# A transformer layer on eight cores: another order of the attention part's work, sines on GpSimd, five row slots

### Which function is being tuned?

```python
xn = layernorm(x)                                   # 16384 x 2048
def attn(x):                                        # H=16 heads, KH=4, HD=128, window 512
    xn2 = x * rsqrt(mean(x*x) + 1e-6) * ln_w
    q, k, v = xn2 @ wq, xn2 @ wk, xn2 @ wv
    q, k = rotate(q, cos, sin), rotate(k, cos, sin)
    # each 512 queries see their own and the previous 512 keys, band 0 <= delta <= 512
    return softmax(where(valid, q @ k.T / sqrt(128), min)) @ v @ wo
def ffn(x):                                         # inner width 8192, int8 weights
    return ((silu(x @ w_gate * s_gate) * (x @ w_up * s_up)) @ w_down) * s_down
x + attn(xn) * silu(ffn(xn))
```

### What was edited?

- A q head's 16 matmuls run in pieces of 5, 5 and 6 in three of four steps, where it was 8 and 8 in two of four.
- The other bank goes by a table (`LATE`, `EARLY`, `f1_at`). `W` tiles of blocks 1 and 2 take one step each (steps 4 to 35), K, V and q of the next group are spread over steps 36 to 63 (they were in 41 to 60).
- K tiles 1 to 3 and the second half of V of group 1 move from the prologue into steps 0 to 11 of block 0. The scores of block 0 wait for K head by head. In the prologue, each chunk's K or V tiles stand ahead of its transposes.
- The sine product and the sum of the rotation go from VectorE to GpSimd.
- `srow` has five slots instead of three. The first two q weight slices have buffers of their own (`qearly`), and in the last projection two of four slices go through `qring`, the first two loaded in block 3.
- xnT is loaded in four pieces of 128 tokens, the first four at steps 8, 14, 20 and 26 of block 3 (it was one load at step 6).

```diff
+NSR = 5
+Q_PART = {0: (0, 5), 1: (5, 10), 2: (10, 16)}
+EARLY = {0: ("K", 1, 1, 0), 1: ("K", 1, 1, 1), 3: ("K", 1, 2, 0), 4: ("K", 1, 2, 1),
+         6: ("V", 1, 4), 7: ("V", 1, 5), 8: ("V", 1, 6), 9: ("V", 1, 7),
+         10: ("K", 1, 3, 0), 11: ("K", 1, 3, 1)}
+LATE = {36: ("V", 0), 37: ("V", 1), 38: ("K", 0, 0), 39: ("K", 0, 1), 41: ("V", 2),
...
 def q_at(b, s):
-    return (s // 4 + 2, s % 4) if b < 4 and s % 4 < 2 and s // 4 < 14 else None
+    return (s // 4 + 2, s % 4) if 0 <= b < 4 and s % 4 < 3 and s // 4 < 14 else None
+def f1_at(b, s):
+    if b == 0 and s in EARLY:
+        return EARLY[s]
+    if 0 <= b < 3 and s in LATE:
+        return LATE[s][:1] + (b + 2,) + LATE[s][1:]
+    if b in (1, 2) and 4 <= s < 36:
+        return "W", b - 1, s - 4
+    if b == 3 and s >= 4 and 32 * (s - 4) // 60 != 32 * (s - 3) // 60:
+        return "W", 2, 32 * (s - 4) // 60
+    return None
...
@@ scores
-            if i == 0:
+            if i == 0 and b > 0:
                 pe.wait_ge(rot_done, ROPE_NO["K", b + 1, 3] + 1)
+            if i % 16 == 0 and b == 0:
+                pe.wait_ge(rot_done, max(ROPE_NO["K", 0, hkv], ROPE_NO["K", 1, hkv]) + 1)
...
@@ tensor, prologue
-        for kc in range(4):
-            k_tile(1, kc, 0)
-            k_tile(1, kc, 1)
-        for t in range(8):
+        k_tile(1, 0, 0)
+        k_tile(1, 0, 1)
+        for t in range(4):
             v_tile(1, t)
...
@@ vector
-            if w >= 3:
-                v.wait_ge(s_stored[w % 3], 16 * (w // 3))
+            if w >= NSR:
+                v.wait_ge(s_stored[w % NSR], 16 * (w // NSR))
...
@@ sync
-            sp.dma_start(out=xnT_sl[:], in_=xn_dram[512 * tch:512 * (tch + 1), :],
+            t0 = 512 * tch + 128 * c
+            sp.dma_start(out=xnT_sl[:, :, 128 * c:128 * (c + 1)], in_=xn_dram[t0:t0 + 128, :],
                          transpose=True).then_inc(xnT_landed, 16)
...
-            if b == 3 and s == 6:
-                load_xnT(0)
+            if b == 3 and s in (8, 14, 20, 26):
+                load_xnT(0, (s - 8) // 6)
...
@@ gpsimd
+        def rotate_sin(key):
+            kind, g, h = key
+            r = ROPE_NO[key]
+            dst = kT[:, h, 512 * g:512 * (g + 1)] if kind == "K" else qa_sb[g % 2][:, h, :]
+            if r >= 1:
+                gp.wait_ge(rot_done, r)
+            gp.wait_ge(swap_done, 2 * r + 2)
+            gp.wait_ge(rope_landed[g % 2], 16 * (g // 2 + 1))
+            gp.tensor_tensor(t2_sb[:], qs_sb[r % 2][:], rope_sb[g % 2][:, 1, :],
+                             ALU.mult).then_inc(ropemul_done, 1)
+            gp.wait_ge(ropemul_done, r + 1)
+            gp.wait_ge(fill_free[BANK[key]], TURN[key] + 1)
+            gp.tensor_tensor(dst, t2_sb[:], t3_sb[:], ALU.add).then_inc(rot_done, 1)
...
+        def load_w3(j):
+            if j % 4 >= 2:
+                load_o(ORING["W", 3, j])
+                return
+            if j < 2:
+                wait_used("Q", 4, 6 + j)
+            else:
+                wait_used("W", 3, j - 4)
+            gp.dma_start(out=qring[j % 2][:], in_=wo_in[j]).then_inc(qring_landed[j % 2], 16)
...
+            if b == 3 and s == 47:
+                load_w3(0)
+            if b == 3 and s == 55:
+                load_w3(1)
```

More of the change, by code:

```diff
@@ L28 @@
 NWD = 6
-def q_at(b, s):
-    return (s // 4 + 2, s % 4) if b < 4 and s % 4 < 2 and s // 4 < 14 else None
[L35 to L43, removed]
+NSR = 5
+Q_PART = {0: (0, 5), 1: (5, 10), 2: (10, 16)}
+HALF = {0: (0, 8), 1: (8, 16)}
+EARLY = {0: ("K", 1, 1, 0), 1: ("K", 1, 1, 1), 3: ("K", 1, 2, 0), 4: ("K", 1, 2, 1),
+         6: ("V", 1, 4), 7: ("V", 1, 5), 8: ("V", 1, 6), 9: ("V", 1, 7),
+         10: ("K", 1, 3, 0), 11: ("K", 1, 3, 1)}
+LATE = {36: ("V", 0), 37: ("V", 1), 38: ("K", 0, 0), 39: ("K", 0, 1), 41: ("V", 2),
[3 rows of a table added]
+def q_at(b, s):
+    return (s // 4 + 2, s % 4) if 0 <= b < 4 and s % 4 < 3 and s // 4 < 14 else None
[9 more added lines that the diff above has]
+    return None
 def ln_at(b, s):
@@ L51, in tr_batch, with rotated_at @@
     return 2 * ch + half
+def rotated_at(b, s):
+    if q_at(b, s) and q_at(b, s)[1] == 2:
+        return "Q", b + 1, q_at(b, s)[0]
+    item = f1_at(b, s)
+    if item and item[0] in "KQ" and item[3] == 1:
+        return item[:3]
+    return None
 ROPE_NO = {}
@@ L73, in number_tiles @@
         ORING["V", 1, j] = len(ORING)
-    for g in range(2):
-        for kc in range(4):
-            roped(("K", g, kc), kc % 2)
-        for t in range(8):
-            bank_user(("V", g, t), t % 2)
+    for kc in range(4):
+        roped(("K", 0, kc), kc % 2)
+    for t in range(8):
+        bank_user(("V", 0, t), t % 2)
+    roped(("K", 1, 0), 0)
+    for t in range(4):
+        bank_user(("V", 1, t), (t + 1) % 2)
     for h in range(2):
-        roped(("Q", 1, h), h)
+        roped(("Q", 1, h), (h + 1) % 2)
     for b in range(4):
         for s in range(64):
-            if q_at(b, s) and q_at(b, s)[1] == 1:
+            if q_at(b, s) and q_at(b, s)[1] == 2:
                 roped(("Q", b + 1, q_at(b, s)[0]), 0)
[L85 to L99, removed]
+            item = f1_at(b, s)
+            if item and item[0] in "VW":
+                bank_user(item, 1)
+                if item[2] % 4 == 0 and item[1] != 1 or item[0] == "W" and item[2] % 4 == 0:
+                    ORING[item[0], item[1], item[2] // 4] = len(ORING)
+            if item and item[0] in "KQ" and item[3] == 1:
+                roped(item[:3], 1)
+            if item and item[0] == "K" and b + 2 == item[1] and item[2] % 2 == 0 and item[3] == 0:
+                ORING["K", item[1], item[2] // 2] = len(ORING)
     for til in range(32):
         bank_user(("W", 3, til), til % 2)
-        if til % 4 == 0:
+        if til % 4 == 0 and til // 4 % 4 >= 2:
             ORING["W", 3, til // 4] = len(ORING)
@@ L177, in build @@
     early.close()
+    early = ExitStack()
+    qearly = [early.enter_context(nc.sbuf_tensor(f"qearly{i}", [128, 16, 256], BF16)) for i in range(2)]
+    early.close()
     qa_sb = [sbB("qa0", [128, 16, 512], BF16), sbB("qa1", [128, 16, 512], BF16)]
@@ L182, in build @@
     band_sb = sbB("bandb", [128, 256], BF16)
-    srow = [sbB(f"srow{i}", [128, 256], F32) for i in range(3)]
+    srow = [sbB(f"srow{i}", [128, 256], F32) for i in range(NSR)]
     bctx.close()
@@ L244, in build @@
     xn2T_landed = [sem(f"xn2T_landed{i}") for i in range(2)]
-    s_stored = [sem(f"s_stored{i}") for i in range(3)]
+    s_stored = [sem(f"s_stored{i}") for i in range(NSR)]
+    qearly_landed = [sem(f"qearly_landed{i}") for i in range(2)]
     const_set = sem("const_set")
@@ L309, in wait_oring @@
                 return qring[j]
+            if kind == "W" and g == 3 and j % 4 < 2:
+                pe.wait_ge(qring_landed[j % 2], 16 * (17 + j // 4))
+                return qring[j % 2]
             n = ORING[kind, max(g, 1), j] if kind == "V" else ORING[kind, g, j]
@@ L356, in v_tile, with q_tile @@
                     ins.then_inc(vproj_done, 1)
-        def q_tile(g, h, half):
+        def q_tile(g, h, lo, hi):
             key = ("Q", g, h)
             n = 8 * (g - 1) + h // 2
-            if half == 0:
+            w = qearly[n] if n < 2 else qring[n % 2]
+            if lo == 0:
                 wait_bank(key)
-                pe.wait_ge(qring_landed[n % 2], 16 * (n // 2 + 2))
-            for k in range(8 * half, 8 * half + 8):
-                ins = pe.matmul(F[BANK[key]][:], qring[n % 2][:, k, 128 * (h % 2):128 * (h % 2 + 1)],
+                if n < 2:
+                    pe.wait_ge(qearly_landed[n], 16)
+                else:
+                    pe.wait_ge(qring_landed[n % 2], 16 * (n // 2 + 1))
+            for k in range(lo, hi):
+                ins = pe.matmul(F[BANK[key]][:], w[:, k, 128 * (h % 2):128 * (h % 2 + 1)],
                                 xn2T[g % 2][:, k, :], start=(k == 0), stop=(k == 15))
@@ L428, in attn_v @@
                 pe.wait_ge(trhigh_evicted, 7 + 1)
-            if i == 0:
-                pe.wait_ge(fill_free[BANK["V", b + 1, 7]], TURN["V", b + 1, 7] + 1)
             if b == 0 and i == 0:
-                pe.wait_ge(fill_free[0], TURN["V", 1, 6] + 1)
+                for t in (2, 3):
+                    pe.wait_ge(fill_free[BANK["V", 1, t]], TURN["V", 1, t] + 1)
+            if b == 0 and i == 32 or b > 0 and i == 0:
+                pe.wait_ge(fill_free[1], TURN["V", b + 1, 7] + 1)
             if qc == 0 and n >= 1:
@@ L447, in tensor @@
         for ch in range(4, 8):
[L448 to L457, removed]
-            k_tile(1, kc, 0)
-            k_tile(1, kc, 1)
-        for t in range(8):
+            if ch < 6:
+                for kc in range(2 * (ch - 4), 2 * (ch - 4) + 2):
+                    k_tile(0, kc, 0)
+                    k_tile(0, kc, 1)
+            else:
+                for t in range(4 * (ch - 6), 4 * (ch - 5)):
+                    v_tile(0, t)
+            ln_row(ch, 0)
+        k_tile(1, 0, 0)
+        k_tile(1, 0, 1)
```

(139 more changed lines are left out.)

### What does the profiler show before the change?

How to read it: one execution, slowest core, us unless ns; L and a number is a source line. 1 busy time by engine, 2 the same in 40 slices (tenths; PEclk the granted TensorE clock), 3 DMA queues, 4 the chain that set the end, 5 groups by cost and what they waited for, 6 DMA issues and landing times.

```text
span 3762.5 us, 51455 instructions; the slowest of 8 cores (3731.6 to 3762.5 us)
## 1 busy us (share of the span) xinstructions
PE 3557.0 (95%) x20032; PEld 1834.9 (49%) x20032; DVE 981.5 (26%) x1802; ACT 808.8 (21%) x1466; POOL 324.8 (9%) x469
## 2 busy tenths in 40 slices
PE   4888898997889999999999999999999999999998
PEld 3546666665654444444444444444444444444443
DVE  6676657665511111101111101111110111111011
ACT  4576556665501010000001000010100001110000
POOL 0000000000010000111000011100000110000011
PEclk9999999999999999999999999999999999999999
DMA  7645866766487675595857649577574956766364
GB/s 201 128 111 116 166 132 143 151 117 130 100 207 169 146 167 134 152 275 171 185 135 159 154 134 280 173 170 160 135 175 127 280 176 159 168 146 148 98 218 151
DMA packets 423660, 606.57 MB, mean 161 GB/s; under 512 B 71552, under 2 KB 350208, under 8 KB 410368
## 3 DMA queue, kind: packets, MB, share of 16 engines
q0 software_dynamic: 312720, 486.60, 54.8%
q1 hardware_dynamic: 110704, 116.68, 10.9%
HBM read 429.20 MB, written 41.94 MB: 125 GB/s over the span
## 4 chain that ended last, share of the span: by engine, by line
PE 86%; DMA 5%; DVE 3%; issue 3%; ACT 2%; SPq 2%; DVEq 0%; ACTq 0%; POOLq 0%
PE dnp L503 12%; PE gu L503 12%; PE gu L508 12%; PE dnp L508 12%; PE dnp L532 10%; PE gu L532 10%; PE fill L365 5%; PE fill L378 5%; DMA wd<-wd 3%; PE fill L342 2%; PE fill L353 2%; PE ptp L417 1%; PE pv L437 1%; PE sc L399 1%; SPq L924 1%
## 5 line engine op out<-in xcount | busy, mean ns | idle before, releaser
L503 PE MATMUL gu<-xnT,wg 128*128 128x512 bf16 x2048 | 462.9, 379 | 0.0
L503 PE MATMUL dnp<-xnT,wg 128*128 128x512 bf16 x2048 | 462.9, 379 | 0.0
L508 PE MATMUL gu<-xnT,wu 128*128 128x512 bf16 x2048 | 462.9, 379 | 0.0
L508 PE MATMUL dnp<-xnT,wu 128*128 128x512 bf16 x2048 | 462.9, 379 | 0.0
L532 PE MATMUL gu<-wd,fuse 128*128 128x512 bf16 x2048 | 443.8, 379 | 4.4 <-DMA wd<-wd 4.4
L532 PE MATMUL dnp<-wd,fuse 128*128 128x512 bf16 x2048 | 443.8, 379 | 2.7 <-DMA wd<-wd 2.7
L532 PEld LDWEIGHTS gu<-wd,fuse 128*128 128x128 bf16 x2048 | 200.2, 98 | 246.7 <-issue 5.8
L532 PEld LDWEIGHTS dnp<-wd,fuse 128*128 128x128 bf16 x2048 | 200.1, 98 | 245.1 <-issue 4.1
L503 PEld LDWEIGHTS dnp<-xnT,wg 128*128 128x128 bf16 x2048 | 200.4, 98 | 241.6
L508 PEld LDWEIGHTS gu<-xnT,wu 128*128 128x128 bf16 x2048 | 200.4, 98 | 241.7
L508 PEld LDWEIGHTS dnp<-xnT,wu 128*128 128x128 bf16 x2048 | 200.3, 98 | 241.7
(11 more groups left out here) (75 smaller groups left out, 2638.7 us busy)
## 6 DMA issues: line engine op xcount, KB each, us to landing
wg<-wg POOLq DMA_DIRECT2D x64, 2048.0 KB, 9.3
wu<-wu POOLq DMA_DIRECT2D x64, 2048.0 KB, 14.4
wd<-wd POOLq DMA_DIRECT2D x256, 512.0 KB, 4.1
qring<-wq POOLq DMA_DIRECT2D x32, 1024.0 KB, 10.0
oring<-wo POOLq DMA_DIRECT2D x32, 1024.0 KB, 10.3
x<-x SPq DMA_DIRECT2D x20, 1024.0 KB, 7.7
s_scr<-srow SPq DMA_DIRECT2D x128, 128.0 KB, 4.0
x<-s_scr SPq DMA_DIRECT2D x64, 256.0 KB, 6.5
```

The source lines that it names most:

```text
L503: pe.matmul(gps[:], wg_sl[sl % 2][:, k, 128 * (i % 4):128 * (i % 4 + 1)], xnT_sl[:, k, :], start=(k == 0), stop=(k == 15))
L508: ins = pe.matmul(ups[:], wu_sl[sl % 2][:, k, 128 * (i % 4):128 * (i % 4 + 1)], xnT_sl[:, k, :], start=(k == 0), stop=(k == 15))
```

### How long did it take before?

| | |
|---|---|
| Time, median of 3 | 3770.0 us (3761.27 to 4327.17) |
| The profiled execution | 3764.03 us, span of its slowest core 3762.5 us |
| TensorE busy | 3557.0 us (95%) |
| VectorE busy | 981.5 us (26%) |
| ScalarE busy | 808.8 us (21%) |
| GpSimd busy | 324.8 us (9%) |
| First matmul of the network (chain) | 1090.23 us |

### What did the forecast say?

The prediction took TensorE to bound the first 1,090 us and left the network's 2,670 us unchanged. Its terms summed to -81 us, 3,765 to 3,684; it predicted 3,685 us, 3,655 to 3,728 in 8 cases of 10.

### What happened to the run time?

Run time went down by 1.0%.

The changed kernel takes 3733.1 us (median of 4: 3709.72, 3730.97, 3735.24 and 3861.21) where the kernel before takes 3768.75: a ratio of 0.9895, 95% interval 0.9872 to 0.9917, so about 1% faster. The forecast was 3,685 us with a range of 3,655 to 3,728. The direction was right, the size was not. Some executions of every kernel here are disturbed and longer, so ratios and intervals use the others alone, and the kernel before with five slots, five of whose six executions were disturbed, has no ratio and is read from its sixth execution and from four undisturbed cores of its profile.

What follows compares the result with a forecast made beforehand.

Steps and rivals of the forecast that it cites:

- Five slots and xnT in pieces, -40 us: TensorE's 46.1 us of waits for VectorE's copies into srow, behind SyncE's 38.50 us xnT load, fall to a few: -40 us.
- The last projection, -15 us: Last output projection: two more slots, filled in block 3, remove the 15.3 us wait for three loads of wo: -15 us.
- K and V tiles moved into block 0, -17 us: 17 us of TensorE work leaves the stretch ahead of block 0, which gets no longer as GpSimd takes the sines: -17 us.
- The clock, -8 us: The granted clock of 0.90 in the stretch with the longest wait should recover: -8 us.
- Even pieces of q, -5 us: Spreading the q pieces evenly over the steps saves time: -5 us.
- New waits, +4 us: Slower sines on GpSimd and more waits for the rotation cost time against the gains: +4 us.

### Why the prediction had the direction right and the size more than twice too large

**Main cause of the outcome.** In the middle core the change gains 15 us in the prologue and block 0 together and 17 in the last output projection, and gains only 7 in block 3, where 26 were to be had. There the four transposing loads of xnT, issued at steps 8 to 26, are slow: on the slowest core one held SyncE's queue for 41.7 us and landed 79.5 us after its issue. The stores that free the `srow` slots stand behind it in that queue and landed only after it did, so TensorE sat idle for 35.9 us. With xnT moved to steps 34 to 52 and nothing else changed, block 3 took 171.6 to 171.9 us on all eight cores (171.9 to 218.8 in the changed kernel, 197.5 in the middle of the kernel before), and the ratio to the kernel before went from 0.9895 to 0.9827, executions of 3694.8 to 3710.2 us. The metric takes the slowest core, and that one had the longest wait. Why the loads are slow at steps 8 to 26 is shown in part only: with the first loads of wg and wu (2 MB each, issued at step 8) moved to step 40 instead, five of eight cores had no load of xnT over 6 us, and three still had some of 14.7 to 30.9 us.

**Five slots and xnT in pieces, -40 us: the step that failed.** The prediction read the 46.1 us of waits for `srow` as waits for a slot, and took it that pieces six steps apart would leave at most a few of them. TensorE's waits for `srow` went from 42 us to 23 in the middle core (median of the eight), and from 46.1 to 52.7 on the slowest: 19 us gained in the one and none in the other. Two things were wrong.
- Not all of it was slots. With five slots alone in the kernel before, block 2's 9.1 us of waits stayed to the tenth (they are VectorE's turn-around), 9.1 us of one wait stayed in block 3, and the gain was about 16 us. Even in the changed kernel with xnT at steps 34 to 52, waits for `srow` were 18 us in the middle core, so the term could give 24 us at best and not 40.
- The pieces did not cost a quarter each. A piece took 2.3 to 41.7 us; in all four they held the queue 36.5 to 83.9 us where the single load held it 36.9 to 39.5. The load of wg and wu at step 8 stood in the kernel and in the trace (in the kernel before, wg was issued at 822.95 us and the single load at 824.59), and it was not asked what the pieces would run beside. The Trainium skill, "DMA: Bandwidth & Descriptors", section "Queues, rings and completion order", says that each DMA engine takes turns between the queue rows that have work, packet by packet; by that rule a transpose on SyncE's queue and a load on GpSimd's slow each other though they are on different queues. The trace agrees in direction: a piece took 41.74 us beside those loads and 3.69 to 8.11 without on the slowest core of each, and the load of wu 34.7 us to land beside pieces where it took 19.0. But the slow spell went on for 60 us after wu had landed, with 23 to 43 GB/s moved from 855 to 875 us, so sharing with those two loads is not all of it, and what kept the engines slow stays open.

**The last projection, -15 us: right.** With its slices through two slots again it took 15.4 us longer.

**K and V tiles moved into block 0, -17 us: near in sum, wrong in its reason.** The prologue lost 20.9 us and block 0 grew by 5.6, so 15.3 net. But the prediction said that block 0 gets no longer because GpSimd takes the sines from VectorE. With the sines back on VectorE block 0 took 202.9 us against 201.5, so it takes in most of the 17 us either way. The sines count in the prologue instead: it was 5.0 us longer with them on VectorE, and the net gain of prologue and block 0 was 8.9 us. GpSimd's products, 1.26 us each where VectorE's took 0.69, cost nothing that shows: the kernel took 3733.4 us without them and 3733.1 with them.

**The clock, -8 us: right in its mechanism, hung on the step that failed.** The long wait was to go and with it the low clock. The wait stayed on the slowest core, and the granted clock there was 0.50 from 865 to 895 us, after TensorE had stood idle from 859. Over 800 to 900 us it was 0.80, under the 0.90 of the kernel before; with xnT at steps 34 to 52 it was 1.00. The Trainium skill, "TensorE: Matmul & The Clock Gate", Part 1, has an idle engine at 1.2 GHz of its 2.4; the rows agree. The median of the cores' mean clocks rose from 0.987 to about 0.991.

**Even pieces of q, -5 us: small at best.** Waits of the scores for the exponentials were 43.7 us and are 40.3. No run here separates this edit.

**New waits, +4 us: wrong in kind.** The prediction expected more waits for the rotation. TensorE's waits for VectorE's rotation products fell instead, from 15.5 us to 1.3. Two effects of the new order that were not forecast stand in their place. The projection tiles of blocks 1 and 2, now one per step, put six of the eight transposing DMAs of xn2 right behind a load of a wo slice and two behind one of wv, so they hold the queue 9.8 to 14.4 us instead of 2.2 to 10.6 (core 5), and use up part of what five slots bridge. And K and V of the next group, interleaved, come so soon after the last projection tile that TensorE waits 4 to 14 us for slices of wk and wv, where it waited for none.

**What the forecast of 81 us became.** Prologue and block 0, 15.3 gained; last projection, 17.0; block 1, 8.6; block 2, 2.4; block 3, 6.9; network, 1.2: the stages' medians sum to 51 us, the median span fell by 47, the slowest by 33.

### What carries over to other kernels?

Before a load is cut or moved, list what other queues issue in the same stretch, and look at its time to landing as well as at its hold on the queue: here a transposing load held its queue for up to 41.7 us, and the stores behind it landed only after its 79.5 us to landing. A wait put down to a copy is not yet a wait for its slot: look whether the copying engine itself waited for the store, block by block, before the whole sum is booked to more slots. On several cores, forecast the slowest one: a wait that hits one core in eight is in the metric in full.

### What was not expected of the hardware?

- Nearly the same work on the hardware queue cost the DMA engines very different time. Its packets, MB and share of engine time between 780 and 900 us, after (first) and before (second), each on its slowest core:

```profile
q1 hardware_dynamic: 8523, 3.19, 56.6%
```
```profile
q1 hardware_dynamic: 9808, 3.54, 16.6%
```

  Fewer packets and bytes took over three times the engines' time, and from 855 to 875 us only 23 to 43 GB/s were moved in all. With xnT at steps 34 to 52 pieces of the same size took 2.1 to 10.3 us.
- TensorE paused for up to 29.8 us in the middle of five matmuls without any releaser that the profile shows, in kernels where the transposing loads of xnT met those of wg and wu. Core 4 of the kernel with two slots in the last projection, in block 3:

```profile
PE pv L466 <- issue: 29.8, 1, 29.8
```

  In the changed kernel the longest such pause was 11.9 us (core 0). In the kernel before, and with xnT moved to steps 34 to 52, none was over 0.3 us; with wg and wu moved instead, none was over 1.1. The trace holds a strong hint at what they waited for. The profile lists a DMA queue q8 of the kind "instruction", with packets of 16 KB. On the core above it started none from 823 to 870 us, and one between 870 and 871, and TensorE went on at 873.07:

```profile
q8 instruction: 1, 0.02, 6.0%
```

  All 15 pauses of over 2 us, in four kernels, look the same: a packet of q8 starts 2.2 to 2.6 us before the pause ends, and it is the first for 20 to 48 us. With xnT at steps 34 to 52 one came every 7.4 to 18.4 us in block 3. So TensorE most likely waited for its own instructions, late behind the transposing loads; no run here shows that by itself.
- With wg and wu moved away instead, three of eight cores still had pieces of 14.7 to 30.9 us, although five had none over 6 us. What met them was not found; with the pieces late it did not occur in the profiled execution.
